# Early x: all W products ahead of the row sums of a graph layer, and scaling of Y in place

## The edit

All four groups of x are loaded ahead of adj, and their statistics taken ahead of the first row sum. The W products no longer wait for d: Y is copied unscaled (copy_Y), and a second activation scales it in place (scale_Y) when d is there. The six early output blocks are begun on 11 in place of 7 adj blocks, in fives between the row sums 6 to 15, the rest behind them; row sums 0 to 5 stand between the W products.

```diff
-EARLY, EARLY_KS = 6, 7
-EARLY_ROUNDS = (range(0, 2), range(2, 6), range(6, EARLY_KS))
+EARLY, EARLY_KS = 6, 11
+EARLY_EACH = 5
...
 # SyncE
+            for i in range(XG):
+                group = slice(i * G, (i + 1) * G)
+                sp.dma_start(x_all[:, group, :], t["x"][:, group, :]).then_inc(x_in[i], 16)
             for i in range(T):
-                if i % 2 == 0 and i // 2 < XG:
-                    group = slice(i // 2 * G, (i // 2 + 1) * G)
-                    sp.dma_start(x_all[:, group, :], t["x"][:, group, :])\
-                      .then_inc(x_in[i // 2], 16)
                 sp.dma_start(arena[:, i * N:(i + 1) * N], t["adjT"][i]).then_inc(adj_in[i], 16)
...
 # GpSimd
-            for i in range(-1, T):
-                if i % 2 and (i + 1) // 2 < XG:
-                    g = (i + 1) // 2
-                    pool.wait_ge(veps_ready, g + 1)
-                    power(rstd[:, g * G:(g + 1) * G], veps[:, g * G:(g + 1) * G])\
-                        .then_inc(rstd_ready, 1)
-                if i < 0:
-                    continue
+            for i in range(XG):
+                pool.wait_ge(veps_ready, i + 1)
+                power(rstd[:, i * G:(i + 1) * G], veps[:, i * G:(i + 1) * G])\
+                    .then_inc(rstd_ready, 1)
+            for i in range(T):
...
 # ScalarE
             def copy_Y(i):
                 act.wait_ge(Y_psum, i + 1)
+                act.activation(Y[:, i, :], psum_Y(i % 2), ACT.Copy).then_inc(Y_copied, 1)
+
+            def scale_Y(i):
+                act.wait_ge(Y_copied, i + 1)
                 act.wait_ge(dinv_ready, i + 1)
-                act.activation(Y[:, i, :], psum_Y(i % 2), ACT.Copy, scale=dinv[:, i:i + 1])\
+                act.activation(Y[:, i, :], Y[:, i, :], ACT.Copy, scale=dinv[:, i:i + 1])\
                    .then_inc(Y_ready, 1)
...
                 if i >= 2:
                     copy_Y(i - 2)
+                if i >= 9 and i % 2:
+                    scale_Y((i - 9) // 2)
+            for i in range(5, T):
+                scale_Y(i)
...
 # VectorE
-            statistics(0)
-            shift(0)
+            for i in range(XG):
+                statistics(i)
+                if i:
+                    shift(i - 1)
             for i in range(T + 2):
...
-                if i % 2 == 0 and 1 <= i // 2 < XG:
-                    statistics(i // 2)
-                if i % 2 and 1 <= i // 2 < XG:
-                    shift(i // 2)
+                if i == 0:
+                    shift(XG - 1)
...
 # TensorE
             def product_W(i):
                 pe.wait_ge(xnT_ready, i + 1)
                 if i >= 2:
-                    pe.wait_ge(Y_ready, i - 1)
+                    pe.wait_ge(Y_copied, i - 1)
...
-            early = [(ORDER.index(i), k) for ks in EARLY_ROUNDS for i in range(EARLY) for k in ks]
+            early = [(ORDER.index(i), k) for k in range(EARLY_KS) for i in range(EARLY)]
+
+            def early_products(n):
+                for _ in range(n):
+                    at, k = early.pop(0)
+                    adj_product(at, (k,), first=True)
+
             for i in range(T + 1):
                 if i < T:
                     transposes(i)
                 if i:
                     product_W(i - 1)
-                if i < T:
-                    rowsum(i)
-
-                for _ in range(0 if i < 4 else 2 if i <= 8 else 4):
-                    at, k = early.pop(0)
-                    adj_product(at, (k,), first=True)
+                if i >= 5 and i % 2:
+                    rowsum((i - 5) // 2)
+            for i in range(6, T):
+                early_products(EARLY_EACH)
+                rowsum(i)
+            early_products(len(early))
...
                     done = EARLY_KS if ORDER[s] < EARLY else 0
-                    cuts = [done, max(9, done + 2), T - 5, T]
+                    cuts = [done, 9 if done < 9 else done + 2, T - 5 if done < 9 else T - 2, T]
```

More of the change, by code:

```diff
@@ L211, in build @@
         xn_ready, xnT_psum, xnT_ready = sem("xn_ready"), sem("xnT_psum"), sem("xnT_ready")
-        Y_psum, Y_ready = sem("Y_psum"), sem("Y_ready")
+        Y_psum, Y_copied, Y_ready = sem("Y_psum"), sem("Y_copied"), sem("Y_ready")
         red_ready, rowsum_ready = sem("red_ready"), sem("rowsum_ready")
```

## The computation

```python
rowsum = adj.sum(axis=1)
d = where(rowsum > 0, rowsum ** -0.5, 0)
x = x + relu((d[:, None] * adj * d[None, :]) @ layernorm(x) @ W + b)
# then, on layernorm(x): softmax gate over 8 experts, best 2 kept,
# x = x + sum over chosen e of gate_e * (gelu(x @ w1[e] + b1[e]) @ w2[e] + b2[e])
```

## Baseline

| what | before |
|---|---|
| median of 3 runs | 422.94 us (422.93 to 423.06) |
| profiled execution, time / span | 426.38 / 424.6 us |
| TensorE busy (matmul) | 370.3 us (87%) |
| VectorE / ScalarE / GpSimd busy | 301.9 / 230.6 / 132.6 us |
| read and written in memory | 39.42 + 13.99 MB |

### One profiled run, no edit

One profiled execution on the slowest core, in us unless ns is written; L12 is line 12 of the kernel. 1 busy time (PEld: TensorE's weight loads), 2 busy tenths in 40 slices (PEclk: granted clock), 3 DMA queues, 4 the chain that ended last, 5 costly groups with the idle time before them and its releaser, 6 DMA issues.

```text
span 424.6 us, 10467 instructions
## 1 busy us (share of the span) xinstructions
PE 370.3 (87%) x3313; PEld 306.6 (72%) x3313; DVE 301.9 (71%) x1002; ACT 230.6 (54%) x491; POOL 132.6 (31%) x125
## 2 busy tenths in 40 slices
PE   0777999999999987971799999999999999999990
PEld 0555888878888866860787888888888887888860
DVE  3778870568889688789587777777777777777760
ACT  2232433367676657665466666666666666666630
POOL 3243120123535352354023332222222222232231
PEclk9969999999999999995799999999999999999996
DMA  7999996115757665642324664443343333334222
GB/s 286 421 419 421 360 301 262 37 40 172 254 186 232 218 195 168 236 161 90 53 40 86 107 65 55 53 52 52 53 53 52 53 53 53 53 53 52 26 28 25
DMA packets 47284, 59.20 MB, mean 139 GB/s; under 512 B 29824, under 2 KB 41344, under 8 KB 43008
## 3 DMA queue, kind: packets, MB, share of 16 engines
q1 hardware_dynamic: 39360, 48.64, 36.8%
q0 software_dynamic: 7152, 9.46, 14.1%
q10 hardware_dynamic: 720, 0.44, 0.4%
HBM read 39.42 MB, written 13.99 MB: 126 GB/s over the span
## 4 chain that ended last, share of the span: by engine, by line
PE 64%; DMA 12%; DVE 11%; POOL 3%; ACT 3%; issue 3%; SPq 1%; POOLq 0%; ACTq 0%
PE PS L1110 15%; PE PS L976 12%; PE PS L1097 8%; PE PS L1099 8%; PE PS L1098 8%; PE PS L1111 8%; DMA stage<-w_in 7%; DMA arena<-adjT_in 3%; DVE arena L762 3%; ACT scratch L449 2%; PE PS L953 2%; POOL rstd L361 1%; POOL xs L386 1%; DVE stats L543 1%; DMA Y<-xs 1%
## 5 line engine op out<-in xcount | busy, mean ns | idle before, releaser
L510 ACT ACTIVATE stage<-PS,b,inv 128x128 f32<-128x128 f32 x312 | 125.8, 454 | 85.8 <-PE PS L1099 85.8
L1097 PE MATMUL PS<-Y,arena 128*128 128x128 f16 x624 | 122.3, 221 | 10.3 <-DMA Y<-xs 8.9
L976 PE MATMUL PS<-Y,arena 128*128 128x256 f32 x512 | 123.8, 390 | 0.0
L1098 PE MATMUL PS<-Y,arena 128*128 128x128 f16 x624 | 122.4, 221 | 0.0
L1099 PE MATMUL PS<-Y,arena 128*128 128x128 f16 x624 | 122.4, 221 | 0.0
L1110 PE MATMUL PS<-arena,stage 128*128 (+1 forms) x312 | 117.7, 379 | 0.0
L398 POOL DMA_INDIRECT y_out<-Y,idu x39 | 64.2, 1647 | 156.8 <-DVE Y L911 134.7
L976 PEld LDWEIGHTS PS<-Y,arena 128*128 128x128 f32 x512 | 94.2, 192 | 10.9
L1097 PEld LDWEIGHTS PS<-Y,arena 128*128 (+1 forms) x624 | 61.9, 99 | 45.9 <-issue 10.5
L1111 PE MATMUL PS<-arena,stage 128*128 (+1 forms) x312 | 85.0, 273 | 0.0
L882 DVE TENSOR_SCALAR stage<-stage,sc 128x512 f16<-128x512 f32 x78 | 37.9, 486 | 46.0 <-ACT stage L510 45.3
(11 more groups left out here) (109 smaller groups left out, 379.4 us busy)
## 6 DMA issues: line engine op xcount, KB each, us to landing
arena<-adjT_in SPq DMA_DIRECT2D x16, 1024.0 KB, 24.5
stage<-w_in SPq DMA_DIRECT2D x16, 1024.0 KB, 6.2
xs<-pad SPq DMA_DIRECT2D x17, 132.5 KB, 19.2
stage<-x_in SPq DMA_DIRECT2D x4, 512.0 KB, 12.5
x<-x_in SPq DMA_DIRECT2D x16, 128.0 KB, 2.5
y_out<-x SPq DMA_DIRECT2D x16, 128.0 KB, 2.0
b2r<-b_in SPq DMA_DIRECT2D x1, 1024.0 KB, 6.9
Y<-xs SPq DMA_TRANSPOSE x39, 3.4
```

Of the source, the lines that this page charges most:

```text
L510: act.activation(g[:, j % 2, h * P:(h + 1) * P], psum_h(h), ACT.Gelu, bias=b1[:, bass.ds(e, 1), h:h + 1].rearrange("p a b -> p (a b)"), sc ...
L976: last = pe.matmul(r, arena[:, c:c + P], Y[:, k, :], start=(k == 0 and not (i < EARLY and i % 2)), stop=(k == T - 1), skip_group_check=True)
L1097: pe.matmul(o, hi, x_hi, start=(k == 0), stop=False)
L1098: pe.matmul(o, hi, x_lo, start=False, stop=False)
```

## On the chip

Faster: a run takes 1.7% less time than it did.

The changed kernel takes 416.18 us (median of 4 runs, 414.42 to 417.44) against 423.0 us for the old one; the ratio is 0.9832 (0.9803 to 0.9861), 6.8 us faster.

What follows compares the result with a forecast made beforehand. TensorE was taken to bound from 39.66 us, a loop of weight loads from about 90 us. A 3.2 us earlier start less 0.6 gives 2.6, plus 1.5, about 4 us: 419.0 us, 8 in 10 between 414.5 and 423.5.

Steps and rivals of the forecast that it cites:

- the four products saved in the first shortened block behind the third: First loop behind block three, TensorE still in its chain: block four products shorter, perhaps 1.5 us more gained.
- those in the other four: Remaining shortened blocks (2 to 5): 6.9 us of TensorE time saved that the loop of weight loads does not pay out.
- a loop of weight loads: From about 90 us: load, ScalarE squares, VectorE split, next x, next load; loads start 14.09 us apart for two blocks.
- TensorE start near 11 us: Start of the kernel: with x up front the first normalised block comes about 1 us later, so TensorE starts near 11 us.
- finish the W products near 36.5 us: First stretch: all W products done near 36.5 us, against the old kernel's 39.66 us.
- four slow steps of 2.2 us and thirteen at 1.3: W products up front: four blocks at 2.2 us while TensorE is slower, then thirteen at 1.3 us.
- The cadence: W products up front: ScalarE sets the pace, three activations per block 1.11 us apart, 1.25 with a fourth in some.
- the head start: Stretch up to block three's end: starts 3.2 us earlier than the old kernel's 39.66 us.
- 0.6 was forecast: W products' end to block three's end: 26 more early products and one row sum replace 10.9 us, net 0.6 us more.
- The counter-case: TensorE slow through the W products, or row sums holding them up: W done near 42 us, about 424.5 us; slower 0.13.

## Afterwards

### Why the prediction was right, and what was mis-sized

**The main cause.** The kernel is faster because the products of x with W no longer stand between row sums that TensorE has to wait for. Between 10 and 40 us TensorE was busy 21.0 of 30 us before and 29.0 after. Done alone, with the six early output blocks begun on 7 adj blocks as before, this takes 410.45 us against 424.69 for the old kernel beside it, and brings the end of the third output block (in the order worked) from 89.7 to 75.3 us: 14.4 us earlier, about the whole gain. TensorE has finished the W products at 33.2 us, where the old kernel at 39.7 us still had nine to do, and from there it needs 42.0 us in place of 50.0. The early loads and statistics of x, the scaling behind the copy and the later row sums were moved together, and no run parts them; in the old kernel the row sums were late because VectorE waited for GpSimd behind the statistics of x, so these belong to it.

**The other half of the change costs time.** Beginning the six early output blocks on 11 in place of 7 adj blocks, done alone in the old order, took 431.3 us against 424.69; with W in front 416.18 against 410.45. It puts 20 more products (8.6 us) ahead of the third block's end, which moved from 75.3 to 83.4 us, and the 13 blocks behind, 20 products lighter, gave back 1.3 us. The measured 6.8 us are the 14 less the 6 to 7.

**Why the lighter blocks hardly pay.** The prediction said that the four products saved in the first shortened block behind the third would be paid, and those in the other four would not, since a loop of weight loads binds there. The number came out: the fourth and fifth block together took 12.9 us in place of 14.2, and the remaining eleven blocks 79.62 us in place of 79.65 (the changed kernel against the one with W in front alone). The reason did not, and in part this was luck. With the loads of weights cut to a quarter the old kernel took 14.21 us for that pair of blocks, and 14.22 without the cut; the changed kernel as a whole fell by only 2.8 us with it. A shortened block and the whole one behind it take 12.9 us wherever the clock stays and ScalarE does not hold TensorE up, which pays 1.3 of the 1.7 us that four products take. In the trace of the changed kernel TensorE's granted clock fell to half, 0.50, in two of the other pairs, which took 14.4 and 14.5 us, and in a third TensorE waited 1.0 us for ScalarE's squares of the weights, and it took 14.3. The falls came behind waits of 1.88 and 1.93 us for VectorE, which with these blocks lighter is busy 12.66 of 12.92 us. With VectorE's split of the weights replaced by a fill (and ScalarE's squares cut to a quarter) the clock stayed, and the blocks behind the third paid 5.2 us in place of 1.3.

**The step that was mis-sized.** The prediction had TensorE start near 11 us and finish the W products near 36.5 us, from four slow steps of 2.2 us and thirteen at 1.3; it started at 10.9 and finished at 33.0 us. Only two blocks were slow (W products of 2.08 and 1.46 us, then 1.03), 4.7 us with their transposes, and the other 14 took (33.03 - 15.64) / 14 = 1.24 us on average. So the usual step was nearly right; the error is two slow blocks too many, and one step too many, since x has 16 blocks. The cadence was said to be ScalarE's. TensorE had no idle time from 20 to 40 us, and from 16 to 22 us ScalarE waited for it three times, 0.3 us each; from there to 30 us neither waited, so which of the two sets the pace there stays open. With 33.0 in place of 36.5 us the head start over the old kernel's 39.66 us is 6.6 us, not 3.2.

**The terms that held.** From the end of the W products to the third block's end: 50.4 us against 50.0 in the old kernel from 39.66 us on, 0.4 us more where 0.6 was forecast. The next pair of blocks: 12.9 against 14.2 us (83.40 to 96.32 and 89.68 to 103.90), 1.3 us where 1.5 was forecast. So 6.6 - 0.4 + 1.3 = 7.5 us against 6.8 measured, which the spread of the runs (414.42 to 417.44 us) covers. The forecast was 4, and 416.18 us lies within its range. The counter-case, TensorE slow through all W products, did not come.

In the old kernel, behind TensorE's longest wait, 3.96 us that ended at 23.47 us, the granted clock was 0.50 from 25 to 28 us, which is 1.2 of the 2.4 GHz, and a W product's four instructions took 2.04 us in place of 1.03. The Trainium skill, page "TensorE: Matmul & The Clock Gate", Part 1, says that the array's clock is halved when TensorE has been idle and given back when it is busy; the trace agrees. For the first products of the changed kernel (2.08 us) the durations agree, but the profile's clock column reads 1.00 there.

### What to carry to other kernels

Work that depends on nothing slow should not be threaded between waits of an in-order engine: with x early and the scaling done afterwards in place, at the price of 16 short activations on ScalarE, TensorE's waits were gone. Work moved ahead is free only while it fills a wait; behind that it delays all that follows, and it pays later only as far as the stage it is taken from really gets shorter. Before products are moved out of a later stage, look how far the next engine there is from having no idle time, and what longer waits do to the engine that they relieve. Read a saving over enough of the stage: here a shortened block by itself took as long as before, and the time was saved in the block behind it. When a change has two halves, time each alone: here one gained 14 us and the other gave 6 to 7 of them away.

### What was not expected of the hardware

With the lighter blocks the clock fell. In the changed kernel TensorE idled 1.46 us and then 1.88 us in the fourth and sixth output block; behind the second wait the granted clock fell to 0.50, which is 1.2 of the 2.4 GHz, and came back (stretches of the changed kernel; columns: stretch, length, busy us and instructions of TensorE, its weight loads, VectorE, ScalarE and GpSimd, granted clock, DMA share, GB/s):

```profile
96.00:99.50 3.50, 1.67 (x9) 1.17 (x8) 3.37 (x27) 2.29 (x4) 1.54 (x3) 1.00 0.46 147
99.50:101.00 1.50, 1.45 (x8) 1.31 (x9) 1.50 (x2) 1.39 (x3) 1.20 (x2) 0.85 0.88 309
101.00:103.00 2.00, 2.00 (x8) 1.73 (x8) 2.00 (x11) 1.29 (x1) 1.72 (x1) 0.50 0.85 302
103.00:105.00 2.00, 2.00 (x9) 1.69 (x8) 1.77 (x13) 1.00 (x1) 0.57 (x1) 0.76 0.47 169
105.00:107.00 2.00, 2.00 (x13) 1.77 (x11) 0.34 (x3) 1.59 (x6) 1.58 (x2) 1.00 0.77 176
```

The timeline of TensorE there, with the wait in brackets, and a group of 18 instructions of the same kind before and after it:

```profile
88.20 4.13 PE L980 MATMUL PS<-Y,arena 128*128 128x256 f32 x18
...
99.55 0.44 PE L948 MATMUL PS<-identf,xn 128*128 128x128 f32 x2 [1.88 <-DVE xn L651]
...
101.81 5.18 PE L980 MATMUL PS<-Y,arena 128*128 128x256 f32 x18
```

The group took 1.05 us longer. With W in front and the early blocks begun on 7 adj blocks the waits at the same places were 1.02 and 1.37 us, and the granted clock stayed at 1.00:

```profile
89.50:95.40 5.90, 4.53 (x25) 3.71 (x24) 5.87 (x29) 4.57 (x7) 3.35 (x3) 1.00 0.59 193
95.40:103.70 8.30, 8.30 (x46) 7.41 (x46) 6.55 (x36) 5.44 (x10) 2.96 (x4) 1.00 0.71 247
```

It is not one trace alone. In the three kernels that begin the early blocks on 11 adj blocks and prepare the weights in full (the change, the old order with 11, the change with its loads cut) the clock fell five times between the fourth and the sixteenth block, each time within about 2 us behind a wait of 1.80 to 2.06 us. A lighter block and the whole one behind it then took 14.4 to 14.7 in place of 12.9 us: a fall, with the longer wait ahead of it, costs 1.5 us or more, and the lighter block had saved 1.3. In the kernels with 7, and in those with the split of the weights replaced by a fill, no wait there was longer than 1.5 us and the clock did not fall. But after one wait of 1.93 us, in the old order with 11, it stayed at 1.00, so the length of one wait does not decide it. No run changes the waits alone, so that they bring the fall is argued from these traces and not shown.
